# The first attention stage as one run over 16 tiles, its weights turned by products with the unit matrix, and compact scores in the second and third attention stages

**Profile.** One profiled execution on the slowest core, in us unless ns is written; L12 is line 12 of the kernel. 1 busy time (PEld: TensorE's weight loads), 2 busy tenths in 40 slices (PEclk: granted clock), 3 DMA queues, 4 the chain that ended last, 5 costly groups with the idle time before them and its releaser, 6 DMA issues.

```text
span 1278.6 us, 16594 instructions
## 1 busy us (share of the span) xinstructions
PE 847.2 (66%) x5217; PEld 615.6 (48%) x5218; DVE 709.3 (55%) x2113; ACT 384.6 (30%) x763; POOL 367.8 (29%) x394
## 2 busy tenths in 40 slices
PE   3877773899546345364682335999888888518883
PEld 2655563466434333353462223666454444418772
DVE  4445336433476877578105875555577877472223
ACT  1222123122111110200230122222577777305551
POOL 2000001205310111410572120016483800107884
PEclk9676655799867667556796565999788899659997
DMA  8840001001140000200116100000000000101114
GB/s 255 251 120 0 0 0 34 19 7 36 56 102 1 0 0 0 57 1 0 34 45 178 47 0 1 1 1 8 1 9 9 2 7 1 34 2 44 43 48 113
DMA packets 80519, 50.03 MB, mean 39 GB/s; under 512 B 24308, under 2 KB 72428, under 8 KB 80458
## 3 DMA queue, kind: packets, MB, share of 16 engines
q1 hardware_dynamic: 75018, 39.15, 11.3%
q0 software_dynamic: 5440, 10.13, 3.1%
HBM read 35.79 MB, written 13.50 MB: 39 GB/s over the span
## 4 chain that ended last, share of the span: by engine, by line
PE 22%; DVE 12%; issue 11%; ACT 6%; POOL 4%; DMA 2%; DVEq 0%; POOLq 0%; SPq 0%
ACT work L2069 4%; PE ps L2004 3%; PE ps L1083 2%; PE ps L1059 2%; PE ps L1061 2%; PE ps L1978 2%; POOL work L1452 2%; PE ps L1991 1%; PE ps L1373 1%; DMA work<-xtok,slots 1%; DVE work L1819 1%; PE ps L650 1%; PE ps L1245 1%; PE ps L1395 1%; ACT cs L2073 1%
## 5 line engine op out<-in xcount | busy, mean ns | idle before, releaser
L389 PE MATMUL ps<-con,work 128*128 128x128 f32 x64 | 17.8, 434 | 106.7 <-DVE work L377 74.5
L1210 POOL DMA_INDIRECT work<-xtok,slots x45 | 45.8, 1017 | 141.8 <-issue 75.9
L2069 ACT ACTIVATE work<-ps 128x1024 f32<-128x1024 f32 (+1 forms) x96 | 82.6, 881 | 9.0 <-PE ps L1978 7.6
L383 POOL TENSOR_TENSOR work<-work,con 128x4 f32<-128x4 f32 x24 | 25.3, 1054 | 203.1 <-DVE work L372 203.1
L1819 DVE TENSOR_SCALAR work<-work 128x1024 f32<-128x1024 f32 (+1 forms) x64 | 52.8, 833 | 22.7 <-ACT work L2069 21.8
L389 PEld LDWEIGHTS ps<-con,work 128*128 128x128 f32 x64 | 11.4, 217 | 111.6 <-DVE work L377 77.4
L1978 PE MATMUL ps<-ax 49*128 49x512 bf16 (+3 forms) x256 | 53.2, 322 | 15.1 <-ACT work L2069 13.8
L1217 POOL DMA_INDIRECT ytok<-work,slots x45 | 44.9, 997 | 47.1 <-DVE work L1331 29.0
L683 POOL TENSOR_TENSOR work<-work,con 128x4 f32<-128x4 f32 x16 | 16.5, 1032 | 144.0 <-DVE work L704 98.4
L394 ACT ACTIVATE work<-ps 128x512 f32<-128x512 f32 x16 | 9.6, 597 | 155.1 <-PE ps L389 155.1
L1991 PE MATMUL ps<-work,wa 128*32 128x320 f32 x512 | 50.3, 465 | 8.9 <-ACT cs L2073 8.0
(11 more groups left out here) (375 smaller groups left out, 2275.4 us busy)
## 6 DMA issues: line engine op xcount, KB each, us to landing
wb<-in_L_ffn_W SPq DMA_DIRECT2D x2, 2048.0 KB, 10.6
wb<-in_L_ffn_W SPq DMA_DIRECT2D x16, 256.0 KB, 6.1
hT<-ytok SPq DMA_DIRECT2D x16, 256.0 KB, 4.6
wa<-in_L_ffn_W SPq DMA_DIRECT2D x2, 1792.0 KB, 14.5
xtok<-hT SPq DMA_DIRECT2D x3, 1024.0 KB, 5.0
ytok<-wb SPq DMA_DIRECT2D x1, 2560.0 KB, 17.3
work<-ytok SPq DMA_DIRECT2D x8, 256.0 KB, 4.6
wa<-in_L_ffn_W SPq DMA_DIRECT2D x7, 256.0 KB, 6.8
```

The lines of the kernel that those rows point to most:

```text
L389: last = eng.transpose(ps[:, 4 * side, j * P:(j + 1) * P], src[:, j, :], ident)
L1210: eng.indirect_dma_start(XE[:, r % XE_DEEP, n, :], None, xtok, row_index(0, 3 * r + n), bounds_check=B * S, oob_is_err=False)\
L2069: eng.activation(hat_places(kind, T, e), gap_banks(kind, e), ACT.Abs).then_inc(sem["gap_read"], 1)
```

**Timings so far.**

| | before |
|---|---|
| median of three runs | 1278.31 us |
| the profiled execution: time, span | 1280.55 us, 1278.6 us |
| TensorE busy | 847.2 us (66% of the span) |
| VectorE busy | 709.3 us (55%) |
| ScalarE busy | 384.6 us (30%) |
| GpSimd busy | 367.8 us (29%) |
| mean granted TensorE clock | 0.764 |
| `a0`, by the timeline | 18.98 to 187.91 us |
| `a1`, two turns of 78 us | 350 to 506 us |
| `a2`, two turns of 37 us | 684 to 758 us |

**Reference program.**

```python
# layer 0: 16 heads of 8 features, keys and values from ctx, one causal mask and one mask on queries
q, k, v = split(norm(x) @ WQ), split(ctx @ WK), split(ctx @ WV)
scores = where(mask + future != 0, -1e9, q @ k.T / sqrt(8))        # 64 x 64 for each head and sequence
x = x + merge(softmax(scores) @ v) @ WO
# layer 1: one head of 128 features
y = norm(x)
y = layernorm(y + softmax(causal(y @ y.T / sqrt(128))) @ y, g1, beta1)
y = layernorm(y + softmax(y @ ctx.T / sqrt(128)) @ ctx, g2, beta2)
y = layernorm(y + relu(y @ w1 + b1) @ w2 + b2, g3, beta3)
x = x + y
# layer 2: one head of 128 features, a mask for each sequence
logits = where(mask == 0, -9e15, norm(x) @ ctx.T / sqrt(128))
x = x + layernorm(softmax(logits) @ ctx, gamma, beta)
```

**Modification.** In `a0` the loop of four turns becomes one straight run over 16 tiles. Queries, keys, values and the attention's output get buffers of their own for alternate groups, and the products of the next group and the output of the last group are put between the steps of the tiles. The eight transposes of a tile's weights become eight float32 products with the unit matrix. The normalisation of the rows moves from VectorE to ScalarE. One of the new key buffers lies in the room of the weights of `f1`, whose load now waits for the end of `a0`.

In `a1` and `a2` only the 64 x 64 blocks are computed and stored side by side (64 columns for each tile instead of 128). In `a1` the causal mask is put into PSUM by a bf16 product ahead of the scores. The exponential writes the blocks into a full-width tile that GpSimd has cleared, so that the sum, the transposes and the product with the values stay as they were. In `a2` the mask tables are compact too. The layer norm with its gain and offset (a pass with mean and root, one with the gain, one with the offset) becomes two passes, the first of which does not need the root. Steps of side 0 no longer wait in line behind those of side 1. TensorE's two turns of `a1` and `a2` are written out instead of looped.

```diff
+        QT0 = [carve(N0, GW), ax[:, 2816:3328]]
+        KB0 = [carve(N0 + 1536, GB, 4, S), wb[:, 5120:7168].rearrange("p (a b c) -> p a b c", a=GB, b=4)]
+        VB0 = [carve(N0 + 3584, GB, 8, 18), ax[:, 1664:2816].rearrange("p (a b c) -> p a b c", a=GB, b=8)]
+        OT0, O0 = ax[:, 3328:3840], ax[:, 3840:4352].rearrange("p (t d) -> p t d", t=GT)
+        NEGMEAN = carve(11348, GT)
...
+            def vals(g):
+                eng.wait_ge(sem["ct_staged"], a0c("ct_staged", g + 1))
+                if g >= 1:
+                    eng.wait_ge(sem["pt_ready"], a0c("pt_ready", (g - 1) * GT + 2))
+                for b in range(GB):
+                    last = eng.matmul(ps[:, 5 + b // 4, (b % 4) * P:(b % 4 + 1) * P], CTD[:, b, :], wv0,
+                                      start=True, stop=True)
+                last.then_inc(sem["v_ps"], 1)
...
+            def scores(t_):
+                g, j = divmod(t_, GT)
+                if t_ >= 1:
+                    eng.wait_ge(sem["sm_in"], a0c("sm_in", t_))
                 if j == 0:
+                    eng.wait_ge(sem["q_ready"], a0c("q_ready", g + 1))
+                    eng.wait_ge(sem["kb_ready"], a0c("kb_ready", g + 1))
+                half = (t_ % 2) * 4 * S
...
+            def weights(t_):
+                g, j = divmod(t_, GT)
+                eng.wait_ge(sem["ex_ready"], a0c("ex_ready", t_ + 1))
+                if t_ >= 1:
+                    eng.wait_ge(sem["pt_ready"], a0c("pt_ready", t_))
+                if t_ == 0:
+                    eng.wait_ge(sem["vb_ready"], a0c("vb_ready", 1))
+                if j == 2 and g + 1 < NG:
+                    eng.wait_ge(sem["vb_ready"], a0c("vb_ready", g + 2))
-                    last = eng.transpose(ps[:, 5 + h // 4, (h % 4) * P:(h % 4 + 1) * P],
-                                         E0[:, j % 2, h * P:(h + 1) * P], ident)
+                    last = eng.matmul(ps[:, 5 + h // 4, (h % 4) * P:(h % 4 + 1) * P],
+                                      E0[:, t_ % 2, h * P:(h + 1) * P], ident, start=True, stop=True)
...
+            keys(0)
+            vals(0)
+            turn_x(0)
+            queries(0)
+            for t_ in range(NT):
+                g, j = divmod(t_, GT)
+                scores(t_)
+                if t_ >= 1:
+                    weights(t_ - 1)
+                if j == 0 and g + 1 < NG:
+                    keys(g + 1)
+                if j == 1 and g >= 1:
+                    turn_o(g - 1)
+                if j == 2 and g >= 1:
+                    project(g - 1)
+                if j == 3 and g + 1 < NG:
+                    queries(g + 1)
+                if t_ >= 1:
+                    values(t_ - 1)
+                if j == 1 and g + 1 < NG:
+                    turn_x(g + 1)
+                if j == 2 and g + 1 < NG:
+                    vals(g + 1)
+            weights(NT - 1)
+            values(NT - 1)
+            turn_o(NG - 1)
+            project(NG - 1)
...
+            normal(0)
+            columns(0)
+            queries(0)
+            for t_ in range(NT):
+                g, j = divmod(t_, GT)
+                if t_ >= 1:
+                    keep(t_ - 1)
+                if j == 1 and g >= 1:
+                    outputs(g - 1)
+                if j == 3 and g + 1 < NG:
+                    queries(g + 1)
+                exp(t_)
+                if j == 0 and g + 1 < NG:
+                    normal(g + 1)
+                if j == 1 and g + 1 < NG:
+                    columns(g + 1)
+            keep(NT - 1)
+            outputs(NG - 1)
...
+            moments(0)
+            keys(0)
+            vals(0)
+            moments(1)
+            for t_ in range(NT):
+                g, j = divmod(t_, GT)
+                if t_ >= 2:
+                    outputs(t_ - 2)
+                scores(t_)
+                if j == 0 and g + 1 < NG:
+                    keys(g + 1)
+                if j == 2 and g >= 1:
+                    project(g - 1)
+                if j == 2 and g + 1 < NG:
+                    vals(g + 1)
+                if j == 3 and g + 2 < NG:
+                    moments(g + 2)
+            outputs(NT - 2)
+            outputs(NT - 1)
+            project(NG - 1)
...
-        def combine_turn_dve(eng, link, st, i):
+                    if k == 0:
...
+                if q == 1:
+                    norm_out(eng, st, i, 1, 0, of_side(xs, i, 0), rows[0]).then_inc(sem["rows_ready"], 1)
+            norm_out(eng, st, i, 1, 1, of_side(xs, i, 1), rows[1]).then_inc(sem["rows_ready"], 1)
...
+        TRI = carve(10560, GT * S // 2).bitcast(BF16)
+        IDB = carve(10480, P // 2).bitcast(BF16)
+        DIFF_ = [part(q, 7)[:, 0:GT * S].rearrange("p (a b) -> p a b", a=GT) for q in SIDES]
+        SEL_ = [part(q, 3)[:, 0:GT * S].rearrange("p (a b) -> p a b", a=GT) for q in SIDES]
+        FLOOR_ = [part(q, 3)[:, GT * S:2 * GT * S].rearrange("p (a b) -> p a b", a=GT) for q in SIDES]
+        HALVES = [slice(S * b, S * b + S) for b in range(2)]
+
+        def tri_act(eng):
+            eng.activation(IDB, ident, ACT.Copy).then_inc(sem["tri_ready"], 1)
+            for r in HALVES:
+                eng.activation(TRI[r, :].rearrange("p (a b) -> p a b", a=GT), b3(const("causal2")[r, r], GT, 1), ACT.Copy)\
+                   .then_inc(sem["tri_ready"], 1)
+
+        def wide_pool(eng, st, i):
+            eng.wait_ge(sem["combined"], count(st, "combined", i, 1))
+            for q in SIDES:
+                last = eng.memset(SC_[q], 0.0)
+            last.then_inc(sem["wide_ready"], 1)
+
+        def scores_pe(eng, st, i, k, q, keys, causal=False):
+            if causal:
+                eng.matmul(ps[:, 4 * q + 1, 0:GT * S], IDB, TRI, start=True, stop=False)
             for j in range(GT):
-                last = eng.matmul(ps[:, 4 * q + 1, j * P:(j + 1) * P], qT[:, j * P:(j + 1) * P], keys(j),
-                                  start=True, stop=True)
+                for b in range(2):
+                    last = eng.matmul(ps[HALVES[b], 4 * q + 1, j * S:(j + 1) * S],
+                                      XT_[q][:, j * P + S * b:j * P + S * b + S], keys(j, b),
+                                      start=not causal, stop=not causal or j == GT - 1,
+                                      tile_position=(0, S * b))
...
         def attend_act(eng, st, i, k):
+            if k == 1:
+                eng.wait_ge(sem["wide_ready"], count(st, "wide_ready", i, 1))
             for q in SIDES:
                 eng.wait_ge(sem["sm_in"], count(st, "sm_in", i, nth(k, q)))
-                eng.activation(SC_[q], SC_[q], ACT.Exp, scale=D ** -0.5).then_inc(sem["ex_ready"], 1)
-            for q in SIDES:
+                for r in HALVES:
+                    last = eng.activation(SC_[q][r, :, r], DIFF_[q][r, :, :], ACT.Exp, scale=D ** -0.5)
+                last.then_inc(sem["ex_ready"], 1)
                 eng.wait_ge(sem["pt_ps"], count(st, "pt_ps", i, nth(k, q)))
                 eng.activation(PTT_[q], ps[:, 4 * q + 2, :], ACT.Copy).then_inc(sem["pt_ready"], 1)
 
         def quad(ap):
             return ap.rearrange("p (a b) -> p a b", a=GT)
 
-        def attend_dve(eng, link, st, i, k, bias):
+        def attend_dve(eng, link, st, i, k, masked=None):
 
             for q in SIDES:
                 eng.wait_ge(sem["sc_ps"], count(st, "sc_ps", i, nth(k, q)))
-                bias(q)
+                raw = ps[:, 4 * q + 1, 0:GT * S].rearrange("p (a b) -> p a b", a=GT)
+                if masked:
+                    link(eng.tensor_tensor(DIFF_[q], raw, SEL_[q], ALU.mult))
+                    link(eng.tensor_tensor(DIFF_[q], DIFF_[q], FLOOR_[q], ALU.add))
+                    raw = DIFF_[q]
                 m = mx[:, GT * q:GT * q + GT]
-                link(eng.tensor_reduce(m, SC_[q], X_AX, ALU.max))
-                eng.tensor_tensor(SC_[q], SC_[q], b3(m, P, 2), ALU.subtract).then_inc(sem["sm_in"], 1)
+                link(eng.tensor_reduce(m, raw, X_AX, ALU.max))
+                eng.tensor_tensor(DIFF_[q], raw, b3(m, S, 2), ALU.subtract).then_inc(sem["sm_in"], 1)
             for q in SIDES:
                 eng.wait_ge(sem["ex_ready"], count(st, "ex_ready", i, nth(k, q)))
                 link(eng.reduce_sum(sm[:, GT * q:GT * q + GT], SC_[q], X_AX))
                 link(eng.reciprocal(rs[:, GT * q:GT * q + GT], sm[:, GT * q:GT * q + GT]))
 
+        def own_keys(q):
...
-        def affine(eng, link, y, g, b, signal=None):
-            link(eng.tensor_tensor(y, y, b3(g, GT, 1), ALU.mult))
-            last = eng.tensor_tensor(y, y, b3(b, GT, 1), ALU.add)
-            if signal:
-                last.then_inc(sem[signal], 1)
-            else:
-                link(last)
+        def centred(eng, link, side, src, g, to):
+
+            for j in range(GT):
+                last = eng.scalar_tensor_tensor(out=to[:, j, :], in0=src[:, j, :], scalar=mv_[side][:, j, 0:1], in1=g,
+                                                op0=ALU.subtract, op1=ALU.mult)
```

(222 more changed lines are left out.)

205 lines of the change are left out of this document (64 added, 141 removed).

**Forecast.** It took TensorE as the busiest engine in the first attention and VectorE as the bound in the second and third. Savings of 42 + 20 + 12 = 74 us gave 1204; it predicted 1205 us, range 1182 to 1235.

**Effect.** Faster: a run takes 5.4% less time than it did.

The changed kernel takes 1208.89 us (median of four runs, 1208.01 to 1211.01) against 1278.22 us of the kernel before in the same comparison: a ratio of 0.9459, 95% interval 0.9443 to 0.9475, 69 us less. The profiled execution has a span of 1206.4 us against 1278.6.

The account below looks back on a forecast made before the run.

Parts of the forecast that it names:

- the straight run removes the ends of the turns: First attention: no turn ends, TensorE nearly always busy, clock near 1.00; stage 127 us instead of 169, 42 us less.
- The ends of three turns: First attention: the straight run removes the ends of three turns, about 10 us each.
- The forecast for a group: First attention: 28 us a group, 112 in all, plus 15 us to fill and drain, 127 us for the stage.
- added products: First attention: eight float32 products take 1.81 us at full clock, against 1.06 for eight transposes; 3 us a group more.
- The waits for ScalarE's copy: First attention: each tile waits about 1 us, partly filled, for ScalarE's copy between weights and values.
- The rival: First attention's clock stays at half: 53 us a group, 45 us more in all, kernel 1291 us; chance of slower 0.03.
- The forecast that the second attention gets 10 us a turn shorter: Second attention, bound by VectorE: less VectorE work and less idling between sides save 10 us a turn, 20 in all.
- The mask passes: Second attention, VectorE: four mask passes vanish, 2.8 us a turn.
- The halved reductions and differences: Second attention, VectorE: eight reductions and differences halve, 2.8 us saved a turn.
- the later norms: Second attention, VectorE: part of the claim that six norms a turn save about 0.25 us each.
- The forecast that the third attention gets 12 us shorter: Third attention, bound by VectorE: mask tables and four passes a side shrink, 6 us a turn, 12 in all.
- The forecast that the load that now waits has 20 us of slack: The weight load that now waits for the end of the first attention has 20 us of slack.

**Why the prediction was right.**

Forecast were 1205 us (1182 to 1235); 1208.89 us were measured, against 1278.22 before. The main cause of the gain is the straight run over the 16 tiles of the first attention. With transposes as before (and with the changes of the second and third attention left in), it took that stage from 168.9 us to 110.9 and the kernel to 1195.37 us. The move of the normalisation to ScalarE and the second set of buffers are part of this straight run and were not measured apart.

- The forecast was that the straight run removes the ends of the turns and keeps TensorE busy and its clock near full. Right, and shown. TensorE's idle time in the stage fell from 37.7 to 16.7 us with transposes (16.5 with products). Its old work took 94.2 us at a mean clock of 0.95 instead of 131.2 at 0.67: by an estimate, 131.2 x 0.67 = 87.9 and 94.2 x 0.95 = 89.5, about the same work at another clock. So of the 58 us, 37 are busy time that shrank with the clock and 21 are waits. The ends of three turns at "about 10 us each" would be more than all the waits that went; the sum does not use that figure.
- The forecast for a group was 21 us of old work, 3 of added products and 4 of waits, 112 us for four groups, and 15 us to fill and drain. The old work was right: TensorE is busy for 50.7 us of 56 in the middle of the run with transposes, 21.1 of the 23.3 us of a group. The waits for ScalarE's copy were put too high: 1.4 us a group (0.25, 0.68, 0.22 and 0.25), not 4, because other products fill them. The products were put too low: eight took 2.05 us at full clock, where half of the 3.62 us at half clock had been assumed, and the stage grew by 14.75 us, not 12. Without the products the forecast for the stage comes to 127 - 12 = 115 us; it took 110.9. The two errors largely cancelled, which is why 127 was forecast and 125.6 measured; that closeness is luck.
- The rival, that the clock stays at half and the kernel ends at 1291 us, did not happen: the mean clock of the stage was 0.96. (Its sum leaves out the 15 us to fill and drain; with them it comes to about 1304 us.) Nor do the products hold the clock up in the straight run, since with transposes it was 1.00 from 54 to 110 us. The Trainium skill, "TensorE: Matmul & The Clock Gate", Part 4: PE-mode transpose, says that the full clock does not engage for transposes. This trace does not bear that out for transposes mixed with products on a busy engine. In the old loop, where TensorE had long gaps, products in place of the transposes raised the mean clock from 0.67 to 0.79 and shortened the stage by 5.4 us; that would fit the Trainium skill, but the products are also longer, and no run here tells the two apart.
- The forecast that the second attention gets 10 us a turn shorter, 20 in all, is the term that was mis-sized: it measured 14.0 us. It was put together as 7 us a turn less work for VectorE and 3 us less idling. The work fell by 11.6 us in two turns (115.8 to 104.2), not 14. The mask passes went as forecast (5.5 us). The halved reductions and differences saved 4.2 us and not 5.6, since a pass over 256 columns takes 0.42 us and not half of 0.69; the later norms saved 2.6 and not 3.0, and the first norm took 0.8 us more. The idle time fell by 2.4 us, from 40.0 to 37.6, and not by 6. As large as that shortfall is a new stop of 3.9 us at the start of the second turn, where the old kernel went on at once; the profile names nothing that VectorE waits for there, and its cause is open:

```profile
375.24 0.69 DVE L1842 TENSOR_TENSOR xs<-xs,work 128x512 f32 x1
378.50 0.61 DVE L1643 SCALAR_TENSOR_TENSOR xs<-hT,gate,xs 128x128 f32 x2 [2.57 <-issue]
380.45 0.61 DVE L1643 SCALAR_TENSOR_TENSOR xs<-hT,gate,xs 128x128 f32 x2 [1.34 <-issue]
```

- With the two sides in the old order and the rest of the change kept, the second attention took 148.2 us. The new order took back 6.4 us: VectorE's waits for TensorE were 35.2 us before the change, 33.7 with the old order and 25.0 with the new, with 3.6 us for ScalarE beside them.
- The forecast that the third attention gets 12 us shorter was right: 72.8 to 60.4 us, of which 2.9 came from the order.
- The forecast that the load that now waits has 20 us of slack was right in effect: the copy behind it is issued 25 us before its first reader (33 before the change), and the time from the first to the second attention is 162.0 us against 162.3.

The sum of the three measured terms is 43.3 + 14.0 + 12.5 = 69.8 us, and 72.2 us in the two profiled spans; the other 2.4 us lie in the stages that were not changed and were not traced to a cause.

**What to carry to other kernels.**

Where an engine is busy for three quarters of a loop but runs at a low clock, take the gaps out first: closing them shortens the waits and, through the clock, the work as well (here by 21 and 37 us). A change that bundles such a step with a second means to the same end (here, dearer instructions that are to hold the clock) should be measured apart, since the second can cost what it no longer brings. In the second attention shorter passes on VectorE left its waits for TensorE nearly as they were (35.2 and 33.7 us); reordering the two independent halves is what shortened them (to 25.0 us, and 3.6 us of waits for ScalarE).

**What was not expected of the hardware.**

- The full clock did not quite halve the time of short float32 products: with products in the old loop, eight of 128 x 128 (16 instructions) took 3.78 us where the clock was 0.50 throughout, and 2.05 us at full clock. Eight transposes took 1.97 and 1.06. (The 3.62 us of the rows read before the change end in a stretch in which the clock rose.)

```profile
116.21 3.78 PE L480 MATMUL ps<-con,work 128*128 128x128 f32 x16
...
116.00:118.00 2.00, 2.00 (x16) 1.79 (x9) 1.58 (x2) 0.00 (x0) 0.00 (x0) 0.50 0.00 0
118.00:120.00 2.00, 2.00 (x12) 1.88 (x11) 0.87 (x1) 1.06 (x1) 0.00 (x0) 0.50 0.00 0
```

- Half the columns cost VectorE 61% of the time: 0.42 us for 256 columns a row, 0.69 for 512.
- In the loop before, the clock fell in one thin stretch and stayed down for long. TensorE was busy for 0.14 us of the 2 us from 128 to 130; the clock fell to half in that stretch and was still there at 146 us, though TensorE was busy for all of the six microseconds that followed, with transposes and value products, and for more than half of each stretch after them:

```profile
126.00:128.00 2.00, 2.00 (x36) 1.83 (x34) 1.80 (x2) 0.13 (x1) 0.00 (x0) 1.00 0.00 0
128.00:130.00 2.00, 0.14 (x4) 0.07 (x2) 0.55 (x2) 1.83 (x2) 0.00 (x0) 0.72 0.00 0
130.00:132.00 2.00, 2.00 (x10) 1.67 (x10) 0.00 (x0) 0.04 (x1) 0.00 (x0) 0.50 0.00 0
132.00:134.00 2.00, 2.00 (x24) 2.00 (x25) 0.00 (x0) 0.98 (x1) 0.00 (x0) 0.50 0.00 0
134.00:136.00 2.00, 2.00 (x27) 2.00 (x27) 0.55 (x2) 0.00 (x0) 0.00 (x0) 0.50 0.00 0
...
144.00:146.00 2.00, 2.00 (x7) 1.27 (x6) 0.47 (x6) 0.00 (x0) 1.21 (x2) 0.50 0.00 0
```
